# Fused graph layer with routed experts: tables turned after five half-taps, their low halves and the mask made sooner, all row scatters together

## The edit

GpSimd: the power for the first norm of quad q+1 stays first, the mask product for quad q follows, and then the normalisation of q+1; all four row scatters of quad q-2 stand together ahead of the second norm of q-1. The low half of x (`xnT_lo`) keeps its place between the second and the third result scatter. VectorE: the low halves of the distance tables (`pairs`) are made after `(TR+1)*GH` and ahead of the sum with bank 6. TensorE: five half-taps instead of three stand ahead of the tables' transposes; the next cuts are at 11, 14, 15 instead of 9, 12, 15.

```diff
-            def rstd_and_normalize(q):
+            def input_rstd(q):
+                wait_quad(pool, ln1_nv, q)
+                pool.tensor_tensor(rstd[:, q.par, :], veps[:, q.par, :], minus_half[:], ALU.pow).then_inc(ln1_rstd, 1)
+
+            def normalize(q):
                 p = q.par
-                wait_quad(pool, ln1_nv, q)
-                pool.tensor_tensor(rstd[:, p, :], veps[:, p, :], minus_half[:], ALU.pow).then_inc(ln1_rstd, 1)
                 pass_quad(pool, ln1_rstd, q, pool_passed)
                 for g in range(QG):
                     last = pool.tensor_scalar(xn[:, p, g, :], x_nat[:, p, g, :], negm[:, p, g:g + 1],
...
-            def scatter_rows(q, graphs):
+            def scatter_rows(q):
...
-                for g in graphs:
+                for g in range(QG):
...
                     wait_quad(pool, xnT_done, front + (-2))
-                    rstd_and_normalize(front)
+                    input_rstd(front)
                 if q.exists():
                     wait_quad(pool, exp_ok, q)
...
                     pool.tensor_tensor(att[:, q.par, :], work[:, E_, :], adjT[:, q.par, :], ALU.mult
                                        ).then_inc(att_ok, 1)
+                if front.exists() and q.exists():
+                    normalize(front)
                 if is_sorted(old):
...
-                    scatter_rows(old, range(0, 2))
+                    scatter_rows(old)
                 if back.exists() and q.exists():
                     end_norm(back)
-                if is_sorted(old):
-                    scatter_rows(old, range(2, QG))
                 n = pick_at(q, 3)
                 if n.exists() and q.exists():
                     scatter_results(n, range(0, 2))
...
                     dve.scalar_tensor_tensor(out=work[:, W_, :], in0=work[:, TR, :], scalar=1.0,
                                              in1=work[:, GH, :], op0=ALU.add, op1=ALU.mult).then_inc(rgh_ok, 1)
+                if front.exists():
+                    wait_quad(dve, pairs_hi, front)
+                    x_raw = msg[:, p, :, D:MSG_COLS + SE]
+                    dve.tensor_tensor(pair_rows(6, 6 + 2 * SE, AWAY + 6), both(x_raw, 2 * SE),
+                                      both(f(pair_rows(0, 2 * SE)), 2 * SE), ALU.subtract).then_inc(pairs_ok, 1)
+                if q.exists():
                     wait_quad(dve, rgh_ok, q)
                     wait_quad(dve, gate_n_i, q)
                     dve.tensor_tensor(work[:, W_, :], bank[6], work[:, W_, :], ALU.add).then_inc(w_ok, 1)
...
-                    wait_quad(dve, pairs_hi, front)
-                    x_raw = msg[:, p, :, D:MSG_COLS + SE]
-                    dve.tensor_tensor(pair_rows(6, 6 + 2 * SE, AWAY + 6), both(x_raw, 2 * SE),
-                                      both(f(pair_rows(0, 2 * SE)), 2 * SE), ALU.subtract).then_inc(pairs_ok, 1)
...
-                    conv2(q, range(0, 3))
+                    conv2(q, range(0, 5))
                     wait_quad(pe, pairs_ok, q)
...
-                    conv2(q, range(3, 9))
+                    conv2(q, range(5, 11))
                     wait_quad(pe, pair_lr_ok, q)
                     pe.matmul(bank[2], pair_l[:], pair_r[:], start=True, stop=True).then_inc(dist_done, 1)
-                    conv2(q, range(9, 12))
+                    conv2(q, range(11, 14))
...
                     turn_close(back)
                     score(back)
                 if q.exists():
-                    conv2(q, range(12, 15))
+                    conv2(q, range(14, 15))
                     wait_quad(pe, exp_ok, q)
                     wait_quad(pe, msg_ok, q)
                     wait_quad(pe, att_ok, q)
```

More of the change, by code:

```diff
@@ L579, in _ @@
             link(pool.memset(ones_bf[:], -float(PLACE)))
-            rstd_and_normalize(Quad(0))
+            input_rstd(Quad(0))
+            normalize(Quad(0))
             pool.wait_ge(bn_vec, 1)
```

## The program it belongs to

```python
d = x.shape[-1]                                    # x here is layernorm(x)
xc = transpose(x, (0, 2, 1))
h = relu(bn1(conv1d(xc, conv1_w, 0)))
h = bn2(conv1d(h, conv2_w, 8))                     # 17 taps
x_conv = transpose(relu(h + xc), (0, 2, 1))
s = x @ w_se.T + b_se                              # 3 columns
sq = sum(s * s, axis=-1)
dist = sq[:, :, None] + sq[:, None, :] - 2.0 * einsum('bnd,bmd->bnm', s, s)
A = exp(-dist) * mask                              # mask = adj
msg = relu(x @ w_msg.T + b_msg)
x_nmp = einsum('bnm,bmd->bnd', A, msg)
gi = concatenate([x_conv, x_nmp], -1) @ w_ih.T + b_ih
gh = x @ w_hh.T + b_hh
r, z = sigmoid(gi_r + gh_r), sigmoid(gi_z + gh_z)
gnn = (1.0 - z) * tanh(gi_n + r * gh_n) + z * x
# the whole: x = x + gnn(layernorm(x)); x = x + ffn(layernorm(x))
# ffn: idx = argmax(xf @ router_w.T + router_b)
#      relu(relu(xf @ W1[idx] + b1[idx]) @ W2[idx] + b2[idx])
```

## The kernel as it stood

| what | value |
|---|---|
| time, median of 3 runs | 977.42 us (975.77 to 977.58) |
| profiled execution | 976.32 us, span 974.6 us |
| granted TensorE clock, mean | 0.958 of full speed |
| TensorE matmuls (PE) busy | 862.2 us, 88% |
| VectorE (DVE) busy | 671.4 us, 69% |
| GpSimd (POOL) busy | 620.6 us, 64% |
| ScalarE (ACT) busy | 452.2 us, 46% |
| scatters of sorted rows, L620 | 124, 1015 ns each |
| scatters of results, L639 | 156, 990 ns each |

### Profiler output for the unedited kernel

How to read it: one execution, slowest core, us unless ns; L and a number is a source line. 1 busy time by engine, 2 the same in 40 slices (tenths; PEclk the granted TensorE clock), 3 DMA queues, 4 the chain that set the end, 5 groups by cost and what they waited for, 6 DMA issues and landing times.

```text
span 974.6 us, 19766 instructions
## 1 busy us (share of the span) xinstructions
PE 862.2 (88%) x5811; PEld 759.1 (78%) x5811; DVE 671.4 (69%) x2245; ACT 452.2 (46%) x1129; POOL 620.6 (64%) x695
## 2 busy tenths in 40 slices
PE   3899999999999999999999999999999999668980
PEld 3888988888888888878888888888888888446760
DVE  5367777677777877777777777777777776667440
ACT  3344544444444555445455555554545545224430
POOL 3445666666666656667666677766766665657774
PEclk9899999999999999999999999999999999757985
DMA  5004111111110112111111111111111111354310
GB/s 150 23 23 78 33 34 33 33 33 33 34 34 23 49 42 56 56 56 40 39 46 49 52 55 49 55 55 55 55 31 40 49 39 56 103 136 107 94 45 11
DMA packets 80592, 50.64 MB, mean 52 GB/s; under 512 B 15675, under 2 KB 76363, under 8 KB 80407
## 3 DMA queue, kind: packets, MB, share of 16 engines
q1 hardware_dynamic: 61894, 31.14, 12.0%
q0 software_dynamic: 9024, 16.61, 5.2%
q10 hardware_dynamic: 9618, 2.22, 1.3%
HBM read 30.92 MB, written 21.10 MB: 53 GB/s over the span
## 4 chain that ended last, share of the span: by engine, by line
PE 28%; DVE 21%; POOL 20%; issue 19%; ACT 6%; DMA 2%; DVEq 2%; ACTq 1%; POOLq 1%; SPq 0%
PE psum L1433 7%; POOL out L639 6%; PE psum L1435 6%; PE psum L1434 6%; POOL h_lo L688 3%; POOL work L693 3%; POOL xnT_lo L675 2%; PE psum L1443 2%; POOL row L629 2%; DVE stats L944 2%; POOL sorted_rows L620 2%; PE psum L1577 2%; DVE work L1314 2%; ACT h L833 2%; ACT h_hi L849 1%
## 5 line engine op out<-in xcount | busy, mean ns | idle before, releaser
L1433 PE MATMUL psum<-h_hi,wt_hi 128*128 128x256 f32 x832 | 249.9, 300 | 0.0
L1435 PE MATMUL psum<-h_hi,wt_lo 128*128 128x256 f32 x832 | 238.1, 286 | 0.0
L1434 PE MATMUL psum<-h_lo,wt_hi 128*128 128x256 f32 x832 | 238.1, 286 | 0.0
L639 POOL DMA_INDIRECT out<-t_out,ids x156 | 154.5, 990 | 56.5 <-issue 43.4
L1433 PEld LDWEIGHTS psum<-h_hi,wt_hi 128*128 128x128 f32 x832 | 158.1, 190 | 7.3 <-issue 3.8
L1434 PEld LDWEIGHTS psum<-h_lo,wt_hi 128*128 128x128 f32 x832 | 158.0, 190 | 2.7
L1435 PEld LDWEIGHTS psum<-h_hi,wt_lo 128*128 128x128 f32 x832 | 157.8, 190 | 0.0
L620 POOL DMA_INDIRECT sorted_rows<-row,slot x124 | 125.9, 1015 | 48.4 <-issue 25.4
L629 POOL TENSOR_TENSOR row<-veps,minus_half 128x4 f32<-128x4 f32 x32 | 33.4, 1043 | 88.6 <-DVE veps L952 88.6
L693 POOL TENSOR_TENSOR work<-xnT,work 128x512 f32<-128x512 f32 x32 | 41.0, 1280 | 58.2 <-ACT work L871 58.2
L759 ACT ACTIVATE t_hid<-psum,t_w 32x128 f32<-32x128 f32 x156 | 43.2, 347 | 72.8 <-PE psum L1462 68.5
(11 more groups left out here) (240 smaller groups left out, 2268.8 us busy)
## 6 DMA issues: line engine op xcount, KB each, us to landing
rows_in<-sorted_rows SPq DMA_DIRECT2D x156, 66.0 KB, 1.9
x_nat<-in_x SPq DMA_DIRECT2D x32, 256.0 KB, 3.3
adj_nat<-in_adj SPq DMA_DIRECT2D x32, 256.0 KB, 3.0
out<-t_out,ids POOLq DMA_INDIRECT x156
sorted_rows<-row,slot POOLq DMA_INDIRECT x124, 2.4
sorted_rows<-fill_row ACTq DMA_DIRECT2D x17, 66.0 KB
work<-in_L_gnn_conv_w SPq DMA_DIRECT2D x1, 1088.0 KB, 9.7
sorted_rows<-fill_row SPq DMA_DIRECT2D x16, 66.0 KB
```

The lines of the kernel that those rows point to most:

```text
L639: pool.indirect_dma_start(out=out_rows[:, :], out_offset=bass.IndirectOffsetOnAxis(ap=ids[:, n.par, t:t + 1].bitcast(u32), axis=0), in_=t_ ...
L1433: pe.matmul(dst, wh, hi, start=start, stop=False)
L1434: pe.matmul(dst, wh, lo, start=False, stop=False)
L1435: return pe.matmul(dst, wl, hi, start=False, stop=stop)
```

## A guess before measuring

TensorE carries the steady loop's step, which closes through all engines. Late steps -1.2 us times about 19 give -23 us, some 11 early steps +1 us: 977.4 - 22 = 955 us, range 943 to 967.

## On the chip

Run time went down by 3.3%.

The change made the kernel faster: 944.74 us, median of 4 runs (942.48 to 947.55), against 977.50 us before (median of 4). The ratio is 0.9665, 95% interval 0.9631 to 0.9699. The profiled execution of the changed kernel took 947.55 us, the slowest of its four, with a span of 945.8 us against 974.6 us. One run of the kernel before, among those beside the last two experiments, took 2677 us; the ratios leave it out.

What follows compares the result with a forecast made beforehand.

Steps and rivals of the forecast that it cites:

- TensorE's waits for the distance tables and for the low half of x: TensorE in late steps: waits of 1.0 us for the tables' low halves and 0.7 us for x's both go.
- The size of a late step's gain, 1.2 us: Late steps: -1.0 - 0.7 + 0.5 = -1.2 us each, times about 19, giving -23 us.
- A new wait of 0.5 us ahead of the turn of the finished state: TensorE in late steps: turn reached after 14 taps instead of 12, sum 0.2 us later; about 0.5 us of wait opens.
- The tables' low halves were to make the sum for the candidate state 0.2 us later: VectorE: the candidate state's sum comes 0.2 us later, with the tables' low halves no longer queued behind it.
- An early step was to lose 0.1 us: Early steps: new delays eat the 1.0 us gained; some 11 steps at about +0.1 us, +1 us in all.
- what that costs, 0.6 us in the prediction: Early steps: two more scatters overfill GpSimd's idle time ahead of the second normalisation; expert choice and VectorE's chain 0.6 us later.
- The strongest counter-case: Second normalisation 1 to 1.5 us late every step, late steps gain nothing; 30 steps at +0.3, 986 us; chance of slower 0.06.
- VectorE's 1.74 us of idle time ahead of `h_less`: VectorE in late steps: 1.74 us idle ahead of `h_less`, claimed enough for VectorE to follow.
- GpSimd's 1.94 us of idle time: GpSimd in early steps: 1.94 us idle ahead of the second normalisation, more than filled by two scatters of 1.27 us.

Runs made afterwards that it cites:

- the last two experiments: Changed kernel with only the half-tap cuts as before, 956.46 us; kernel before with only the four row scatters together ahead of the second normalisation, 957.18 us.

## Afterwards

### Why the prediction was right in its time and wrong in two of its terms

The prediction was 955 us with a range of 943 to 967; 944.74 was measured. Its direction and the engines that it named were right. That it is in range is partly luck, since its errors have opposite signs: the late steps gave 15 us more than it said, the early ones took 13 us more, and 4 us came off the start, which was not in its sum.

- **What was to go: TensorE's waits for the distance tables and for the low half of x.** Right. Both are gone in late steps (from 1.0 and 0.7 us a step in the list of waits to none), and TensorE is busy 99% of the time there instead of 93%.
- **The size of a late step's gain, 1.2 us, was too small: it was 2.0 us** (26.98 to 24.98), 38 us over 19 steps instead of 23. The term that was mis-sized is what goes. It was taken from the list of waits, where the modelled ends of matmuls hide part of a hole. In the late step looked at, the list has 1.10 us at the tables and 0.47 at the low half of x, 1.6 together; from start to start the holes are 1.27 and 0.64, and a third one ahead of the message product, which the prediction overlooked, is 0.31, together 2.2.
- **A new wait of 0.5 us ahead of the turn of the finished state was charged, and 0.3 came.** The list of waits has only 0.9 us of it in the whole run, but from start to start TensorE stands 0.31 us there in each late step. What opens it is not that 14 half-taps stand ahead of it and not 12, as the prediction has it: two more half-taps of 0.38 us bring TensorE there later. It is that the hole of 1.27 us ahead of them is gone, which brings TensorE there 1.27 - 0.76 = 0.5 us sooner. With the tables' low halves and the cuts as before, the hole at the tables is back and this one is gone.
- **The tables' low halves were to make the sum for the candidate state 0.2 us later.** In a late step they cost it next to nothing: the product ahead of them began at 539.35 and took 1.95 us, and the sum began at 541.34, 0.04 us after its end. In an early step of the changed kernel they take 1.22 us in place of 0.20, beside GpSimd's work, and the sum begins 1.27 us after the end of the product. That was not in the sum for the early steps.
- **An early step was to lose 0.1 us and lost 1.2** (22.94 to 24.17), 13.6 us over 11 steps. The mechanism was named: four row scatters fill GpSimd's idle time ahead of the second normalisation, and the expert choice waits on it. The mis-sized term is what that costs, 0.6 us in the prediction. It was measured against the time at which the normalisation's input used to arrive. But without the hole at the tables, and with two half-taps fewer between the state and the message product, the input comes 6.56 us after the state instead of 7.88, and the scatters hold it up for 1.9 us. With the scatters two and two in early steps alone, the early step took 22.00 us and the kernel 921.11 us, so they cost the changed kernel 2.2 us an early step and 23.6 us in all.
- **The strongest counter-case, that VectorE's chain closes the loop of the late step and nothing is gained,** did not come: VectorE's 1.74 us of idle time ahead of `h_less` was enough, as said, and nothing of it is left in the changed kernel.

**The main cause of the outcome is that three holes of TensorE in a late step, 2.2 us, were closed together, with only 0.3 us of a new one: the late step fell from 26.98 to 24.98 us, with TensorE busy 99% of it.** The parts support each other. With the scatters put back two and two around the second normalisation, the late step is 27.11 us, no better than before, and the kernel 966.40 us: TensorE then waits 2.0 us a step for the low half of x, while the early steps (22.01 us) and the start give its gain. With the first normalisation back ahead of the mask, TensorE waits 1.1 us for the mask product in each step and the kernel takes 974.04 us. With the old cuts of the half-taps alone it takes 956.46 us, with the cuts and the tables' low halves as before 957.63 us. Taken out one at a time, the scatters' place, the mask's place, and the tables with the cuts are worth 21.7, 29.3 and 12.9 us, 64 us in all where the change brought 33: a wait that one part leaves open takes most of what the others gain.

What a part is worth depends on what stands beside it. Put in one after another, the scatters together took the kernel from 977.22 to 957.18 us, the mask's place on top of them to 957.63, the tables' low halves to 956.46 and the cuts to 944.74. So the mask's place, worth 29.3 us when it alone is taken out, brought nothing while the hole at the tables was open. The scatters' place is the one part that was tried alone, and it pays alone, with the late step at 26.03 us and the early step at 22.94 us, as before.

So the early loss is not the scatters' alone. In the same order the early step took 22.94, 23.62, 24.12 and 24.17 us: the mask's place adds 0.7 us and VectorE's order 0.5, once the scatters stand together. Without the scatters together these parts make the early step shorter than before, 22.01 us.

### What to carry to other kernels

An idle stretch on an engine off the critical path is slack only at the present pace. When a change also speeds up the others, measure the slack against the time at which its input will come, not the one at which it came: with GpSimd's 1.94 us of idle time, two more scatters left the early step as long as it was while they were the only change, and cost 2.2 us a step once the tables came sooner. Where one loop runs through phases with different work, price an order for each phase; here the two phases want different orders, and giving each its own took the kernel to 921 us. And read holes in TensorE from start to start: one of 0.3 us in every late step of the changed kernel stands in no list of its waits.

### What the runs showed of the hardware

A VectorE operation with two float32 inputs in SBUF stretches when it starts while GpSimd runs a two-input operation. In an early step the low halves of the tables took 1.22 us beside GpSimd's `h_lo` in the changed kernel, and 0.20 us with the scatters split, when `h_lo` had ended:

```profile
241.34 0.68 DVE L1318 SCALAR_TENSOR_TENSOR work<-work 128x512 f32<-128x512 f32 x1
...
241.54 1.76 POOL L692 TENSOR_TENSOR h_lo<-h_less,h_hi 128x576 fp32r<-128x576 f32 x1 [1.12 <-ACT h_hi L853]
242.15 1.22 DVE L1323 TENSOR_TENSOR pairs<-msg,pairs 128x48 fp32r<-128x48 f32 x1
```

```profile
224.60 1.43 POOL L694 TENSOR_TENSOR h_lo<-h_less,h_hi 128x576 fp32r<-128x576 f32 x1 [0.26 <-ACT h_hi L855]
224.64 1.94 DVE L1320 SCALAR_TENSOR_TENSOR work<-work 128x512 f32<-128x512 f32 x1
226.50 0.20 DVE L1325 TENSOR_TENSOR pairs<-msg,pairs 128x48 fp32r<-128x48 f32 x1
```

The stretch moves from one operation to another rather than going away: in the second kernel it is the product ahead (L1320) that takes 1.94 us. In the changed kernel the same product (L1318) takes 0.68 us: it starts 0.20 us before `h_lo`, runs beside it for 0.48 us and is not stretched, while `h_lo` takes 1.76 us in place of 1.43. So the operation that starts first runs its time, and in both kernels the VectorE operation that starts second lasts until `h_lo` has ended. The Trainium skill, GPSIMD Engine Reference, section "Key points", says that GpSimd shares its SBUF interfaces with VectorE and contends with VectorE instructions that have two SBUF inputs; the traces agree, with 0.68 us against 1.94 for the same operation. So where an operation is put on one engine also sets how long the other's take, and the price of a small operation cannot be read from where it stood before.

A row scatter holds GpSimd for 0.97 us (the first of a group for 1.07), and 0.30 us pass to the next; the four together are 4.9 us, 226.54 to 231.44, of a 24 us step of the changed kernel.
